# Query norm with tokens on partitions, in a fused attention and feed-forward kernel

## What was changed

From batch 2 on, the queries are transposed by TensorE right after the first inner tile, so that tokens lie on partitions (`query_turn`). ScalarE squares them from the `turn` banks, where it squared them from the projection before, and VectorE sums each head's 16 channels along the row, adds the epsilon and takes the first guess. GpSimd forms the factor -0.5 times the mean square itself and runs the same Newton steps. VectorE multiplies the turned queries by the inverse roots, TensorE transposes the result back (`query_back`), and VectorE multiplies it by the memory straight from the `turn` banks. The second layer runs six inner tiles of token tiles 0 and 2 ahead of `query_back`, and except in the last batch the low parts of the last two inner tiles come after VectorE's `query_normalise`.

```diff
-        QSUM_AT = 1
+        QSUM_AT = 0
@@ gpsimd: query_norm
+                if plain(b):
+                    pool.tensor_tensor(q_nms[:, :], q_ms[:, :], half_neg[:, 0:1].to_broadcast([P, QN]), ALU.mult).then_inc(nms_ok, 1)
+                    pool.wait_ge(nms_ok, b - 1)
@@ scalar: evacuate, then the new squares
-                    act.activation(q_sq[:, h], src, ACT.Square, scale=scale)
+                    if not plain(b):
+                        act.activation(q_sq[:, h], src, ACT.Square, scale=scale)
...
+            def query_squares(b):
+                act.wait_ge(q_turned, b - 1)
+                for h in range(NC):
+                    ins = act.activation(q_sq[:, h], turn[h][:, :], ACT.Square)
+                ins.then_inc(q_squared, 1)
...
-                        query_ms(b)
+                            query_squares(b)
...
-                    if m == WIDEN_AT and b is not None:
+                    if m == WIDEN_AT and first:
                         query_widen(b)
@@ vector
+            def query_sum(b):
+                dve.wait_ge(q_squared, b - 1)
+                dve.tensor_reduce(q_ms[:, :], q_sq[:, :, :].rearrange("p c (q e) -> p (c q) e", e=HD), AX.X,
+                                  ALU.add).then_inc(q_summed, 1)
+            def query_mean_seed(b):
+                dve.wait_ge(q_summed, 2 * b - 3)
+                dve.tensor_scalar(q_ms[:, :], q_ms[:, :], 1.0 / HD, RMS_EPS, ALU.mult, ALU.add).then_inc(q_summed, 1)
+                dve.wait_ge(q_summed, 2 * b - 2)
+                dve.tensor_scalar(seed[:, :], q_ms[:, :].bitcast(i32), 1, -1, ALU.logical_shift_right,
+                                  ALU.bitwise_xor).then_inc(seed_ok, 1)
+            def query_normalise(b):
+                dve.wait_ge(qrs_ok, b + 1)
+                for h in range(NC):
+                    n = QN // NC
+                    dve.tensor_tensor(q_sq[:, h].rearrange("p (q e) -> p q e", e=HD),
+                                      turn[h][:, :].rearrange("p (q e) -> p q e", e=HD),
+                                      q_rs[:, h * n:(h + 1) * n].unsqueeze(2).to_broadcast([P, n, HD]),
+                                      ALU.mult).then_inc(q_scaled, 1)
@@ vector: combine
-                    dve.tensor_tensor(q_t[:, h], q_t[:, h], memory[:, h], ALU.mult).then_inc(v_at, 1)
+                    dve.tensor_tensor(q_t[:, h], turn[h][:, :] if plain(b) else q_t[:, h], memory[:, h],
+                                      ALU.mult).then_inc(y_mul, 1)
@@ vector: ffn_tiles
-                    if m == QSUM_AT and b is not None and not first:
-                        query_seed(b)
+                    if m == 1 and b is not None and not first:
+                        query_sum(b)
+                    if m == 2 and b is not None and not first:
+                        query_mean_seed(b)
...
-                    if 1 <= m <= lows:
+                    if 1 <= m <= (NH - 2 if late else lows):
                         low(f, m - 1)
...
@@ vector: step
-                ffn_tiles(f, b, None if last else b + 1, lows=lows)
-                query_scale(b)
+                ffn_tiles(f, b, None if last else b + 1, lows=lows, late=not last)
+                query_normalise(b)
+                if not last:
+                    for m in range(NH - 2, NH):
+                        low(f, m)
                 combine(b)
@@ tensor
+            def query_turn(b):
+                pe.wait_ge(proj_read, b * NM + NM)
+                for h in range(NC):
+                    for j in range(NT):
+                        mm = pe.transpose(turn[h][:, j * P:(j + 1) * P], q_t[:, h, j * P:(j + 1) * P], ident[:, :])
+                mm.then_inc(q_turned, 1)
+            def query_back(b):
+                for h in range(NC):
+                    pe.wait_ge(q_scaled, b * NC + h + 1)
+                    for j in range(NT):
+                        mm = pe.transpose(turn[h][:, j * P:(j + 1) * P], q_sq[:, h, j * P:(j + 1) * P], ident[:, :])
+                    mm.then_inc(qrs_ps, 1)
@@ tensor: ffn_out (the last batch likewise)
-                query_spread(b)
                 early, rest = range(NH - 2), range(NH - 2, NH)
                 down(f, (0,), early)
                 down(f, (2,), early)
+                query_back(b)
                 down(f, (0,), rest)
                 down(f, (1,))
-                pe.wait_ge(q_scaled, b * NC + NC)
+                pe.wait_ge(y_mul, b * NC + NC)
                 ln_turn1(b + 1)
@@ tensor: attend_and_expand
                     if m == QSUM_AT:
-                        query_sums(b)
+                        query_turn(b)
```

More of the change, by code:

```diff
@@ L227, in adaln_attention_ffn_kernel @@
         qwide_ok = sem("qwide_ok")
+        q_turned, q_squared, q_summed, nms_ok, y_mul = (
+            sem("q_turned"), sem("q_squared"), sem("q_summed"), sem("nms_ok"), sem("y_mul"))
         y_ok, wo_ps, x1_ok, wga_ok = sem("y_ok"), sem("wo_ps"), sem("x1_ok"), sem("wga_ok")
@@ L321, in gate_of, with plain @@
             return gates[:, which, bass.ds(b, 1)]
+        def plain(b):
+            return not isinstance(b, int) or b >= 2
         def peeled(f):
@@ L646, in ffn @@
                         high(f, m - 1)
-                    if m == QSUM_AT and b is not None and not first:
-                        query_ms(b)
+                    if m == QSUM_AT and b is not None:
+                        if not first:
+                            query_squares(b)
                     if following is not None and m in XN_AT:
                         normalise1(following, XN_AT.index(m))
-                    if m == WIDEN_AT and b is not None:
+                    if m == WIDEN_AT and first:
                         query_widen(b)
@@ L895, in combine @@
                 for h in range(NC):
-                    dve.wait_ge(q_scaled, b * NC + h + 1)
+                    if plain(b):
+                        dve.wait_ge(qrs_ps, b * NC + h + 1)
+                    else:
+                        dve.wait_ge(q_scaled, b * NC + h + 1)
                     if h == 0:
                         dve.wait_ge(gated_ok, (b + 1) * 2 * NC)
-                    dve.tensor_tensor(q_t[:, h], q_t[:, h], memory[:, h], ALU.mult).then_inc(v_at, 1)
+                    dve.tensor_tensor(q_t[:, h], turn[h][:, :] if plain(b) else q_t[:, h], memory[:, h],
+                                      ALU.mult).then_inc(y_mul, 1)
                 for h in range(NC):
-                    dve.wait_ge(v_at, b * V_AT + 5 * NC + h + 1)
+                    dve.wait_ge(y_mul, b * NC + h + 1)
                     dve.tensor_tensor(q_t[:, h], q_t[:, h], gv[:, h], ALU.subtract).then_inc(y_ok, 1)
-            V_AT = 6 * NC
+            V_AT = 5 * NC
             def gate_weights(b):
@@ L1044, in ternary, with ffn_tiles @@
                 dve.tensor_tensor(mag, mag, w, ALU.subtract).then_inc(tern_ok, 1)
-            def ffn_tiles(f, b=None, following=None, first=False, lows=NH):
+            def ffn_tiles(f, b=None, following=None, first=False, lows=NH, late=False):
                 for m in range(NH):
@@ L1066, in ffn_tiles @@
                         add_squares(f, (m - NH + 2,))
-                if lows == NH:
+                if lows == NH and not late:
                     low(f, NH - 1)
@@ L1574, in _ @@
                 if m == QSUM_AT:
-                    pe.wait_ge(f_scaled, NT)
-                    query_sums(2)
+                    query_turn(2)
+            pe.wait_ge(f_scaled, NT)
             ffn_out(1, 2)
@@ L1591, in _ @@
             attend_and_expand(B - 1)
-            query_spread(B - 1)
             early, rest = range(NH - 2), range(NH - 2, NH)
@@ L1595, in _ @@
             down(B - 2, (2,), early)
+            query_back(B - 1)
             pe.wait_ge(hid_ok, (B - 1) * NH)
```

## The computation

```python
h = layernorm(x) * (1 + ca) + sa
q, k, v, a, g = split(h @ w_in.T, 5)                    # each (8, 512, 16 heads, 16)
q = q * rsqrt(mean(q * q, axis=-1) + RMS_EPS)           # the query norm
memory = scan(clip(sigmoid(a + 2), 0.6, 0.9995), tanh(k) * v)
y = sigmoid(g) * (q * memory) + (1 - sigmoid(g)) * v
x = x + ga * (y @ w_out.T)
h = layernorm(x) * (1 + cb) + sb
gate, up = split(h @ wq_gu.T, 2)                        # 1024 inner channels each
x = x + gb * (rms_norm(silu(gate) * up) @ wq_p.T)
```

## The kernel as it stood

| | |
|---|---|
| time, median of 3 | 408.04 us (407.95 to 409.49) |
| profiled execution | 412.26 us, its span 410.5 us |
| TensorE matmul busy | 384.2 us, 94% of the span |
| VectorE busy | 357.6 us, 87% |
| ScalarE busy | 287.2 us, 70% |
| GpSimd busy | 123.2 us, 30% |
| chain that ended last | TensorE 78%, ScalarE 7%, VectorE 6% |

### Its profile

One profiled execution on the slowest core, in us unless ns is written; L12 is line 12 of the kernel. 1 busy time (PEld: TensorE's weight loads), 2 busy tenths in 40 slices (PEclk: granted clock), 3 DMA queues, 4 the chain that ended last, 5 costly groups with the idle time before them and its releaser, 6 DMA issues.

```text
span 410.5 us, 6888 instructions
## 1 busy us (share of the span) xinstructions
PE 384.2 (94%) x2252; PEld 238.1 (58%) x2257; DVE 357.6 (87%) x746; ACT 287.2 (70%) x512; POOL 123.2 (30%) x192
## 2 busy tenths in 40 slices
PE   4879799997899999999999999999999999989995
PEld 4434556633656758554865586558645774548454
DVE  5499987887989699989999899989998998797886
ACT  3468795867577297779868786878697869650491
POOL 3051550062030061506070606160424240351300
PEclk9699899969999999999999999999999999999999
DMA  7993011000000000100010001000100010010001
GB/s 265 394 360 109 1 46 59 2 1 0 2 0 2 1 2 0 53 0 2 2 51 0 0 0 51 0 0 0 51 0 0 0 52 0 0 53 2 26 26 51
DMA packets 13589, 17.07 MB, mean 42 GB/s; under 512 B 488, under 2 KB 12288, under 8 KB 13312
## 3 DMA queue, kind: packets, MB, share of 16 engines
q1 hardware_dynamic: 13568, 16.80, 11.8%
HBM read 12.59 MB, written 4.21 MB: 41 GB/s over the span
## 4 chain that ended last, share of the span: by engine, by line
PE 78%; ACT 7%; DVE 6%; issue 6%; POOL 1%; DMA 1%; POOLq 0%; DVEq 0%; SPq 0%; ACTq 0%
PE ring L1294 24%; PE ring L1360 19%; PE rows L1387 12%; PE ring L1343 7%; PE turn L1274 4%; PE rows L1323 3%; PE ring L1367 2%; PE rows L1246 1%; PE turn L1333 1%; DVE wraw L926 1%; DVE hidden_all L933 1%; ACT xn L625 1%; PE turn L1382 1%; DMA x_all<-in_L_attn_x_dram 1%; ACT hidden_all L505 1%
## 5 line engine op out<-in xcount | busy, mean ns | idle before, releaser
L1360 PE MATMUL ring<-ffn_in,wguT 128*128 128x512 f16 x512 | 116.7, 386 | 4.1 <-ACT hidden_all L505 1.7
L1360 PEld LDWEIGHTS ring<-ffn_in,wguT 128*128 128x128 bf16 x512 | 50.2, 100 | 66.1 <-issue 3.8
L1294 PE MATMUL ring<-h_hi,win_hi 128*128 128x512 f16 x160 | 60.6, 379 | 1.5 <-ACT hidden_all L490 1.5
L600 ACT ACTIVATE wraw<-ring,now_f 128x512 f32<-128x512 f32 x64 | 43.9, 686 | 24.7 <-PE ring L1360 24.0
L1294 PE MATMUL ring<-h_hi,win_lo 128*128 128x512 f16 x160 | 60.6, 379 | 0.0
L1294 PE MATMUL ring<-h_lo,win_hi 128*128 128x512 f16 x160 | 60.6, 379 | 0.0
L926 DVE SCALAR_TENSOR_TENSOR wraw<-ring,now_f,wraw 128x512 f32<-128x512 f32 x64 | 47.7, 746 | 11.1 <-PE ring L1360 7.0
L1387 PE MATMUL rows<-wprojT,hidden_all 128*128 128x256 bf16 x480 | 55.2, 273 | 0.9 <-DVE hidden_all L933 0.9
L1387 PEld LDWEIGHTS rows<-wprojT,hidden_all 128*128 128x128 f16 x480 | 46.8, 98 | 7.8 <-DVE hidden_all L933 1.7
L933 DVE TENSOR_TENSOR hidden_all<-wraw,hidden_all 128x512 f16<-128x512 f32 x64 | 47.3, 740 | 1.2 <-ACT hidden_all L606 1.1
L606 ACT ACTIVATE hidden_all<-wraw 128x512 f16<-128x512 f32 x64 | 39.8, 622 | 2.1 <-DVE wraw L926 2.0
(11 more groups left out here) (222 smaller groups left out, 709.3 us busy)
## 6 DMA issues: line engine op xcount, KB each, us to landing
x_all<-in_L_attn_x_dram SPq DMA_DIRECT2D x8, 512.0 KB, 9.9
out_dram<-x_all SPq DMA_DIRECT2D x7, 512.0 KB, 3.0
wraw<-in_L_ffn_w_gate_up_dram SPq DMA_DIRECT2D x1, 2048.0 KB, 13.1
gates<-gate_rows_dram SPq DMA_DIRECT2D x2, 1024.0 KB, 4.6
ffn_in<-in_L_wmod_dram SPq DMA_DIRECT2D x3, 512.0 KB, 7.5
wraw<-in_L_ffn_w_proj_dram SPq DMA_DIRECT2D x1, 1024.0 KB, 9.4
recur<-in_L_attn_w_in_dram SPq DMA_DIRECT2D x1, 768.0 KB, 5.5
recur<-in_L_attn_w_in_dram SPq DMA_DIRECT2D x2, 256.0 KB, 5.8
```

The lines of the kernel that those rows point to most:

```text
L600: act.activation(silu_g[:, m % 2], ring[2 * ((m + 1) % 2)][:, :], ACT.Silu, scale=now_f[:, 2 * NC:2 * NC + 1]).then_inc(silu_ok, 1)
L1294: mm = pe.matmul(ring[n % 4][:, :], w, r[:, h, :], start=(k == 0), stop=(k == 5))
L1360: mm = pe.matmul(ring[2 * ((m + 1) % 2) + which][:, :], wguT[:, h, at:at + P], r[:, h, :], start=(k == 0), stop=(k == 3))
```

## A guess before measuring

VectorE's chain up to the second layer was taken to bound each batch: 0.5 us later opening plus 0.88 us turn, 1.4 us a batch, 8.4 us for six, perhaps 1 us for late roots; forecast 416.5 us, 411.5 to 420.5.

## On the chip

New time over old: 1.0196, so slower.

The changed kernel takes 417.94 us (median; 416.11 to 420.38) against 408.76 us for the kernel before in the same comparison, a ratio of 1.0196 (95% interval 1.0151 to 1.0241), or some 8 us, 6.2 to 9.9 by the interval; the two medians by themselves lie 9.2 us apart. The profiled execution took 416.11 us, its span 414.4 us. That of before took 412.26 us, well above its median: up to its first residual at 113.00 us it had a mean granted clock of 0.92, and the execution after, up to the same place at 110.28 us, 0.97. So the two spans aren't compared; the batches are.

A forecast was written before the change was run, and what follows sets the result against it.

The forecast's parts named there:

- The main cause: VectorE's gapless chain to the sixth low part: the queries' sum (1.2 us) in front takes back TensorE's saving; slower: 0.83.
- TensorE's saving of 0.82 us a batch: TensorE: two turns of 0.88 us replace rows of 1.70 and 0.88 us; counted in all six batches, 403.1 us.
- the spread of the roots: TensorE's row spreading the queries' inverse roots before the change, 0.88 us; each new turn was expected to take the same.
- The loss a batch: Each of six batches: second layer opens later and the second turn comes behind that point, 1.4 us together.
- a later opening of the second layer: TensorE's second layer opens at 238.5 instead of 237.96, 0.5 us later, though TensorE could be there at 236.3.
- the turn behind it: The second turn of the queries on TensorE, 0.88 us, now comes behind the second layer's opening instead of ahead.
- Where TensorE waits: TensorE waits for VectorE at the opening of the second layer, which comes 0.5 us later than before.
- GpSimd's roots: GpSimd's inverse roots start about 3 us later, which costs little where the early tiles cover them.
- The last batch: The later roots cost perhaps 1 us there, where the output projection has less ahead of it.
- The total: Whole kernel: 8.4 us lost over six batches, forecast 416.5 us, range 411.5 to 420.5; slower by over 0.5%: 0.83.

## Review

### Why the prediction was right, and what it mis-sized

- **The main cause: right, and shown.** The changed kernel is slower because in each batch TensorE now waits 2.04 us for VectorE and saves only 0.82 us of its own. The forecast was that VectorE, working without a gap between the second product and the sixth low part, takes back what TensorE saves, because the sum of the queries' squares now stands in that chain. With the sum cut from 1,024 to 64 squares, which leaves out 15 of each head's 16 (0.96 us less of VectorE's time), a batch of the loop fell from 43.55 to 42.59 us and the kernel from 1.0196 to 0.9994 times the time of before. With the full sum put back into the same chain, behind the first guess and read by nobody, they were 43.62 us and 1.0199 again (the ratio less surely, since in that run's trace the last batch was 4 us longer than the change's, and the clock had a part in it). The same sum added to the kernel before, alone, cost 0.97 us a batch and 1.41%.
- **TensorE's saving of 0.82 us a batch: right.** The new turns took 0.88 and 0.87 us to the next row, as the spread of the roots had. Of the saving 0.45 us came to light when VectorE's chain was shortened further (short sum, and 0.7 us of gate product moved behind the low parts): 41.87 us a batch against 42.32 us before, 0.9912 of the time. The rest was still lost to 0.36 us of waits for VectorE.
- **The loss a batch: a little too large.** Forecast were 1.4 us, of which 0.5 us for a later opening of the second layer and 0.88 us for the turn behind it; measured were 1.23 us, with the opening 0.34 us later (16.73 against 16.39 us from the first gate and up matmul). The sum's estimate, 1.2 us, met the row (1.21 us), but only 1.13 us of it pass before the next operation starts.
- **Where TensorE waits: incomplete.** The forecast named only the opening of the second layer. Of TensorE's 2.04 us of waits a batch, 1.27 us lie at the fifth and sixth inner tiles, which need the products of the third and fourth; the opening has the last 0.77 us. The sum stays the same, since all of it is one chain of VectorE's.
- **GpSimd's roots: right to leave them out of the loop.** They started 2.6 us later and ended just in time, 0.04 us ahead of VectorE's normalising. Starting them 1 us earlier, with the chain as long as in the change, left the batch at 43.62 us.
- **The last batch: the late roots cost next to nothing there, and something unforeseen changed.** The forecast was perhaps 1 us more, for the roots. They ended 0.04 us ahead of the normalising there too (369.46 and 369.50), which followed the product before it by 0.70 us, where 0.66 us is usual. From the first gate and up matmul to the output projection the batch grew from 21.37 to 21.75 us. VectorE's products of query and memory now stand behind the second turn (1.06 us of idle time ahead of them), and TensorE's idle time ahead of the output projection grew from 0.91 to 1.59 us. Against that, in the kernel before one low part took 2.47 us, beside an addition of GpSimd's, where such an operation takes 0.68 us; in the changed kernel that addition comes behind the later roots, and no low part is long. Without the long one an estimated 1.8 us would come off before's figure, so the 0.4 us are an estimated 2.2 us lost and 1.8 us won. That the addition holds up the low part is read from when the two ran; no run moved it.
- **The total.** Forecast 416.5 us, measured 417.94 us, in the range of 411.5 to 420.5. The sum was 8.4 us for six batches, without the 1 us for the roots; the ratio says 8.0. Five batches of about 1.23 us and the last make 6.6 us in the traces, from 113 us of the one before and 110 us of the one after to their ends. That lies within the 6.2 to 9.9 us of the interval, but the batches lost less than forecast, so that the total came as near as it did is in part luck.

### What to carry to other kernels

An engine that is busy all the time need not be the only one without slack: here TensorE had no wait at all in the loop, and VectorE's chain ran only 0.33 us ahead of TensorE's need at the sixth inner tile and 0.38 us ahead at the opening of the second layer. So one more sum of 1.13 us on VectorE, added to the kernel before with TensorE's work unchanged, cost 0.97 us a batch. Before moving work off the busiest engine, read the timeline of the engine that takes it, from its last idle time to every point where another engine waits for it; the tightest of these points sets what is free. An idle time ahead of that stretch (VectorE's 1.40 us in the kernel before) helps only if the new work can be done in it, and here the sum came behind it. The Trainium skill, "Perfetto Trace Analysis", section "Optimization Strategies", advises to optimise the engine that keeps the matmul engine waiting; the run with 1.7 us less on VectorE up to the opening (the sixth low part ended 14.99 us behind the first gate and up matmul, against 16.67 us), and the same TensorE work, agrees: 0.9912 of the time before.

### What the runs showed of the hardware that was not expected

The 64-element sum took 0.25 us, against 1.21 us for 1,024, so sixteen times fewer elements save about 80%. And in the last batch a single low part of VectorE took 2.47 us in the kernel before, 2.81 us in the run with the sum put back and 2.18 us in the kernel before with one more sum, against 0.68 us as a rule, and nothing of the kind in the other three traces. In the last batch GpSimd does a residual addition (`x_all<-x_all,ffn_g`) right behind the roots. In the kernel before the two meet:

```profile
363.29 2.36 POOL L421 TENSOR_TENSOR x_all<-x_all,ffn_g 128x1024 f32<-128x1024 f32 x1
363.73 2.47 DVE L933 TENSOR_TENSOR hidden_all<-wraw,hidden_all 128x512 f16<-128x512 f32 x1
```

In the changed kernel they do not:

```profile
367.84 0.67 DVE L979 TENSOR_TENSOR hidden_all<-wraw,hidden_all 128x512 f16<-128x512 f32 x1
369.42 2.36 POOL L430 TENSOR_TENSOR x_all<-x_all,ffn_g 128x1024 f32<-128x1024 f32 x1
```

In all three traces with a long low part the addition was under way when the low part started, and the low part ended 0.55 us behind the addition's end (366.20 and 365.65 above). In the other three the addition started 0.9 us behind the end of the low part. Not every operation of VectorE's is held beside it: in the changed kernel the normalising ran from 369.50 to 370.79 beside the addition and took 1.29 us for two, as in the loop. That the addition is the cause is read from these times; no run moved it.
